# Window attention scores on TensorE: from masked 64-row query copies to 32-row matmuls on the queries in place

### What does this kernel compute?

```python
xn = _ln(x, norm1_g, norm1_b)
xs = jnp.roll(xn, (-SHIFT, -SHIFT), axis=(1, 2))
xw = xs.reshape(...).reshape(-1, N, C)                     # N = 49
q, k, v = split((xw @ qkv_w.T + qkv_b), 3, HEADS, HD)      # HEADS = 6, HD = 32
attn = jnp.einsum('bnhd,bmhd->bhnm', q * SCALE, k)         # the scores
attn = softmax(attn + rpb + mask, axis=-1)
out = jnp.einsum('bhnm,bmhd->bnhd', attn, v)
x = shortcut + roll(out @ proj_w.T + proj_b)
h = gelu(_ln(x, norm2_g, norm2_b) @ fc1_w.T + fc1_b)       # exact gelu
x = x + h @ fc2_w.T + fc2_b
```

### What does the change do?

Each head's scores become a matmul of its own: 32 rows, 49 stationary columns taken from `q_full` as it lies, 49 moving. Two heads of one tile write partitions 0 to 48 and 64 to 112 of one PSUM bank. For each window and product four matmuls follow each other instead of two, so 288 a stage instead of 144, each with its weight load. `spread_queries`, `q_heads`, their clearing and the semaphore `q_spread` are gone, and `s_full` counts four a pair of tiles. The ranks of all steps, the spare banks (`SPARE`) and the share of idle time filled with matmuls of zeros (`IDLE_SHARE`) have new values, and the first warm-up goes round all banks.

```diff
-IDLE_SHARE, SHORTEST_IDLE, WARM_LENGTH = 60, 500, 170
+IDLE_SHARE, SHORTEST_IDLE, WARM_LENGTH = 90, 500, 170
...
-TURN_START = (-163466, -123576, -89230, -38955, 11211, 44500, 119217, 141648)
+TURN_START = (-663191, -441902, -339685, -209086, -86387, 44974, 187202, 413027)
...
-    "spread_queries": ("dve", 3, 900, 927723),
...
-    "scores": ("pe", 6, 640, 236471), "biased": ("dve", 6, 480, 335834),
+    "scores": ("pe", 6, 640, 268686), "biased": ("dve", 6, 480, 578289),
...
     "scores": lambda s, i: [("scores", i - 1, s)] if i % 2 else
-                           [("spread_queries", min(i, 2), s), ("queries_keys_lo", 2 if i == 0 else 3, s)]
+                           [("queries_keys_lo", 2 if i == 0 else 3, s)]
                            + [("queries_keys_45_lo", 1, s)] * (i > 0),
...
-SPARE = {"nt": 2, "qk": 3, "ql": 1, "v": 3, "s": 2, "o": 2, "yt": 2, "ny": 2, "f": 3}
+SPARE = {"qk": 3, "ql": 1, "v": 3, "s": 2, "pt": 1, "o": 2, "pj": 2, "yt": 3, "ny": 3, "f": 3}
...
-        q_heads = [sb(f"q_heads{i}", [128, 2, NW, 2, NP], f16) for i in range(3)]
...
-            def window_scores(t, n, w, product):
+            def window_scores(t, n, half, w, product):
 
                 par, p = TURN[n]
                 tile, at = (2, CB * par) if p == PH - 1 else (par, CB * p)
-                r, win = slice(at, at + CB), slice(N * w, N * w + N)
+                r = slice(at + HD * half, at + HD * half + HD)
+                win, rows = slice(N * w, N * w + N), slice(NP * half, NP * half + N)
                 q_part, k = ((0, k_hi), (0, k_lo), (1, k_hi))[product]
-                queries = q_heads[tile][r, q_part, w].rearrange("p a n -> p (a n)")
-                return nc.tensor.matmul(bank("s", n, t)[:, win], queries,
+                return nc.tensor.matmul(bank("s", n, t)[rows, win], q_full[tile][r, q_part, win],
                                         k[tile][r, win], start=product == 0, stop=product == 2,
                                         skip_group_check=True)
...
-                    pe.wait_ge(q_spread, 3 * t + (1 if i == 0 else 3))
...
                     for product in range(3):
-                        one = window_scores(t, first, w, product)
-                        two = window_scores(t, second, w, product)
+                        lasts = [window_scores(t, n, half, w, product)
+                                 for half in range(2) for n in (first, second)]
                 if i % 2 == 1:
-                    one.then_inc(s_full, 1)
-                    two.then_inc(s_full, 1)
+                    for last in lasts:
+                        last.then_inc(s_full, 1)
...
-            def spread_queries(t, tile):
-
-                if tile == 2:
-                    dve.wait_ge(ql_lo, 2 * t + 1)
-                else:
-                    dve.wait_ge(qk_lo, 4 * t + tile + 1)
-                wait(dve, s_full, 2 * PH * t)
-                for half in range(2):
-                    last = dve.tensor_scalar(
-                        q_heads[tile][:, :, :, half, 0:N].rearrange("p a w n -> p (a w) n"),
-                        q_full[tile][:, :, :].rearrange("p a (w n) -> p (a w) n", n=N),
-                        vec[:, HEAD_MASK + half:HEAD_MASK + half + 1], None, ALU.mult)
-                last.then_inc(q_spread, 1)
```

More of the change, by code:

```diff
@@ L47 @@
 WARM_UPS = (26, 8)
-IDLE_SHARE, SHORTEST_IDLE, WARM_LENGTH = 60, 500, 170
+IDLE_SHARE, SHORTEST_IDLE, WARM_LENGTH = 90, 500, 170
 TURN = ((0, 0), (0, 1), (0, 2), (1, 1), (1, 0), (1, 2))
 LOOKAHEAD = 0.00106
-TURN_START = (-163466, -123576, -89230, -38955, 11211, 44500, 119217, 141648)
+TURN_START = (-663191, -441902, -339685, -209086, -86387, 44974, 187202, 413027)
 STEPS = {
[L66 to L73, removed]
-    "spread_queries": ("dve", 3, 900, 927723),
-    "values": ("pe", 2, 1640, -3854), "values_act": ("act", 2, 380, -164724),
-    "values_dve": ("dve", 2, 460, 595785),
-    "scores": ("pe", 6, 640, 236471), "biased": ("dve", 6, 480, 335834),
[L78 to L86, removed]
[4 rows of a table removed]
-    "hidden": ("pe", HT, 1660, -936247), "activate": ("act", 12, 942, -770033),
-    "hidden_lo": ("pool", 12, 890, -524720), "add_fc2_bias": ("pool", 2, 1200, -2049351),
-    "contract": ("pe", 3 * HT, 500, 416398), "contracted": ("dve", 3, 480, 577817),
@@ new lines @@
+    "statistics_1": ("dve", 4, 520, 1115234), "deviation_1": ("dve", 1, 900, -4456006),
+    "inverse_1": ("pool", 1, 1300, 1148608),
+    "normalise_1": ("pool", 4, 970, -1319636),
+    "to_channels_1": ("pe", 3, 340, -1037725),
+    "normed_hi_1": ("act", 3, 380, -1160829), "normed_lo_1": ("dve", 3, 480, 214081),
+    "queries_keys": ("pe", 2, 1660, -3914268), "queries_keys_45": ("pe", 2, 930, 783339),
+    "queries_keys_hi": ("act", 4, 470, -2246242), "queries_keys_lo": ("dve", 4, 540, 820260),
@@ new lines @@
+    "queries_keys_45_hi": ("act", 2, 470, 298423), "queries_keys_45_lo": ("dve", 2, 540, -42520),
+    "values": ("pe", 2, 1640, -345088), "values_act": ("act", 2, 380, -673856),
+    "values_dve": ("dve", 2, 460, 340878),
+    "scores": ("pe", 6, 640, 268686), "biased": ("dve", 6, 480, 578289),
+    "row_maxima": ("dve", 6, 480, 407834), "subtract_max": ("pool", 6, 800, 1353805),
+    "exponent": ("act", 6, 420, 112647), "row_sums": ("dve", 6, 480, 312264),
+    "inverse_sums": ("dve", 6, 120, 257784), "normalise": ("pool", 6, 800, -272264),
@@ new lines @@
+    "turn_probs": ("pe", 8, 290, -440084), "probs_first": ("act", 8, 420, -2236638),
+    "probs_second": ("dve", 8, 480, 457360),
+    "attend": ("pe", 8, 500, -1032255), "attended_hi": ("act", 2, 940, 406809),
+    "attended_lo": ("dve", 2, 1080, 689094),
+    "project": ("pe", 2, 1700, -2368961), "shortcut": ("pool", 2, 1200, -1829497),
+    "projected": ("dve", 3, 480, 296877),
[4 rows of a table added]
+    "hidden": ("pe", HT, 1660, -1697227), "activate": ("act", 12, 942, 283616),
+    "hidden_lo": ("pool", 12, 890, -622414), "add_fc2_bias": ("pool", 2, 1200, -1330113),
@@ L94 @@
+    "contract": ("pe", 3 * HT, 500, 682961), "contracted": ("dve", 3, 480, 666995),
 }
@@ L130 @@
     "queries_keys_45_lo": lambda s, i: [("queries_keys_45_hi", i, s)],
-    "spread_queries": lambda s, i: [("queries_keys_45_lo", 0, s) if i == 2 else
-                                    ("queries_keys_lo", i, s), ("scores", 5, s - 1)],
     "values": lambda s, i: [("normed_lo_1", 2, s), ("attend", 2 * NPAIR - 1, s - 1)],
@@ L418, in swin_block @@
         ql_full, ql_hi, ql_lo = sem("ql_full"), sem("ql_hi"), sem("ql_lo")
-        q_spread = sem("q_spread")
         v_full = sem("v_full")
@@ L620, in warm_up @@
                 pe.wait_ge(zeros_ready, 1)
-                for _ in range(count):
-                    nc.tensor.matmul(ps[:, BANKS - 1, 0:T], zeros[:, 0:128], zeros[:, :],
-                                     start=True, stop=True)
+                for n in range(count):
+                    nc.tensor.matmul(ps[:, n % BANKS if count > BANKS else BANKS - 1, 0:T],
+                                     zeros[:, 0:128], zeros[:, :], start=True, stop=True)
             def to_tokens_2(u, g):
@@ L924, in queries_keys_hi @@
                     act.wait_ge(bias_ready, 1)
-                wait(act, s_full, 2 * PH * t)
+                wait(act, s_full, 4 * PH * t)
                 act.activation(k_hi[i % 2][:, :] if i // 2 else q_full[i % 2][:, 0, :],
@@ L1054, in clear_pads @@
                     dve.memset(pads[:, :, :, N:NP], 0.0)
-                for pads in q_heads:
-                    dve.memset(pads[:, :, :, :, N:NP], 0.0)
             def statistics_1(t, g):
@@ L1218, in biased @@
                     dve.wait_ge(bias_table, 1 + t // PLAIN)
-                dve.wait_ge(s_full, 2 * PH * t + n // 2 * 2 + 2)
+                dve.wait_ge(s_full, 4 * PH * t + n // 2 * 4 + 4)
                 wait(dve, p_exp, 2 * PH * t + n + 1 - PH)
@@ L1268, in _ @@
                       "normed_lo_1": normed_lo_1, "queries_keys_lo": queries_keys_lo,
-                      "queries_keys_45_lo": queries_keys_45_lo, "spread_queries": spread_queries,
+                      "queries_keys_45_lo": queries_keys_45_lo,
                       "values_dve": values_dve,
```

### What does the profiler show before the change?

How to read it: one execution, slowest core, us unless ns; L and a number is a source line. 1 busy time by engine, 2 the same in 40 slices (tenths; PEclk the granted TensorE clock), 3 DMA queues, 4 the chain that set the end, 5 groups by cost and what they waited for, 6 DMA issues and landing times.

```text
span 417.5 us, 11998 instructions; the slowest of 8 cores (415.5 to 417.5 us)
## 1 busy us (share of the span) xinstructions
PE 380.3 (91%) x4407; PEld 255.0 (61%) x4407; DVE 320.6 (77%) x848; ACT 266.8 (64%) x564; POOL 278.0 (67%) x346
## 2 busy tenths in 40 slices
PE   5784964988799999999999999999999999999996
PEld 2663642764565766676667666766576657666553
DVE  6484599999896899789978997899489967945601
ACT  1531522436587848885787679676967696687490
POOL 6449065617739974997499749993994299657491
PEclk9688868898999999999999999999999999999999
DMA  7960100010000102001300130003000300010011
GB/s 189 301 215 2 58 2 1 2 55 7 2 2 3 59 30 89 3 21 42 117 2 2 59 117 2 3 2 119 0 4 2 117 2 2 3 59 2 19 40 59
DMA packets 5672, 18.93 MB, mean 45 GB/s; under 512 B 766, under 2 KB 2174, under 8 KB 5616
## 3 DMA queue, kind: packets, MB, share of 16 engines
q1 hardware_dynamic: 4544, 13.85, 10.0%
q10 hardware_dynamic: 1072, 4.32, 3.4%
HBM read 13.35 MB, written 4.82 MB: 44 GB/s over the span
## 4 chain that ended last, share of the span: by engine, by line
PE 67%; POOL 11%; DVE 9%; DMA 4%; issue 4%; SPq 2%; ACT 2%; ACTq 0%; POOLq 0%; DVEq 0%
PE ps L595 24%; PE ps L814 16%; PE ps L758 5%; PE ps L740 5%; DMA xs<-in_x_win 4%; PE ps L591 4%; PE ps L603 4%; PE ps L704 3%; PE ps L644 3%; POOL xtok L1338 3%; POOL h_lo L1367 2%; POOL xs L1359 2%; POOL rstd L1308 1%; POOL probs L1383 1%; PE ps L633 1%
## 5 line engine op out<-in xcount | busy, mean ns | idle before, releaser
L1367 POOL TENSOR_TENSOR h_lo<-gelu,h_hi 128x392 f16<-128x392 f32 x96 | 89.7, 941 | 22.0 <-ACT h_hi L967 20.0
L1383 POOL TENSOR_TENSOR probs<-expd,row_inv 128x392 f32<-128x392 f32 x48 | 39.5, 847 | 44.9 <-DVE row_inv L1245 44.9
L967 ACT ACTIVATE gelu<-ps,bias 128x392 f32<-128x392 f32 x96 | 63.2, 658 | 4.0 <-PE ps L595 3.9
L967 ACT ACTIVATE h_hi<-ps,bias 128x392 f16<-128x392 f32 x96 | 63.8, 664 | 0.0
L1359 POOL TENSOR_TENSOR xs<-xs,vec 128x784 f32<-128x784 f32 (+1 forms) x32 | 37.5, 1193 | 35.6 <-DMA xs<-in_x_win 35.6
L814 PE MATMUL ps<-h_hi,w_hi 128*128 128x392 f16 (+1 forms) x192 | 48.4, 336 | 0.3 <-POOL h_lo L1367 0.3
L814 PE MATMUL ps<-h_hi,w_lo 128*128 128x392 f16 (+1 forms) x192 | 47.5, 329 | 0.0
L814 PE MATMUL ps<-h_lo,w_hi 128*128 128x392 f16 (+1 forms) x192 | 47.5, 329 | 0.0
L1308 POOL TENSOR_TENSOR rstd<-var,power_sb 98x4 f32<-98x4 f32 (+1 forms) x25 | 29.9, 1196 | 20.5 <-DVE less L1091 20.4
L881 ACT ACTIVATE x_tok<-ps,shift,rstd 98x192 f32<-98x192 f32 x60 | 25.9, 510 | 23.3 <-POOL shift L1311 23.3
L704 PE MATMUL ps<-k_hi,q_heads 64*128 64x49 f16 x768 | 23.3, 188 | 18.0 <-issue 9.5
(11 more groups left out here) (150 smaller groups left out, 1061.2 us busy)
## 6 DMA issues: line engine op xcount, KB each, us to landing
xs<-in_x_win SPq DMA_DIRECT2D x8, 588.0 KB, 4.0
out_dram<-xs SPq DMA_DIRECT2D x7, 588.0 KB, 2.9
xtok<-in_x_tok ACTq DMA_DIRECT2D x6, 588.0 KB
score_bias<-in_mask SPq DMA_DIRECT2D x6, 196.0 KB, 13.2
xtok<-in_x_tok SPq DMA_DIRECT2D x1, 588.0 KB
out_dram<-xs SPq DMA_DIRECT2D x3, 196.0 KB, 1.9
stage<-in_w_fc SPq DMA_DIRECT2D x1, 576.0 KB, 17.6
stage_a<-in_w_a SPq DMA_DIRECT2D x1, 480.0 KB, 11.4
```

Of the source, the lines that this page charges most:

```text
L967: act.activation(tile, bank("f", i, m)[:, 0:T], ACT.Gelu, bias=bias[:, BF1 + j:BF1 + j + 1], scale=1.0 / W_SCALE).then_inc(done, 1)
L1367: pool.tensor_tensor(h_lo[par][:, j, :], gelu[:, i % HT, :], h_hi[par][:, j, :], ALU.subtract).then_inc(low_done, 1)
L1383: pool.tensor_tensor(probs[:, par, p].rearrange("p g b n -> p (g b) n")[:, :, 0:N], expd[:, n % PH, :].rearrange("p (w n) -> p w n", n=N), ...
```

### What were the times without the change?

| | before |
|---|---|
| median time | 419.8 us |
| profiled execution: time, span of its slowest core | 419.25 us, 417.5 us |
| TensorE (PE) busy | 380.3 us, 91% |
| VectorE (DVE) busy | 320.6 us, 77% |
| GpSimd (POOL) busy, ScalarE (ACT) busy | 278.0 us, 266.8 us |
| chain that ended last: PE, POOL, DVE | 67%, 11%, 9% |
| L1201, the masked query copies (DVE, 48 instructions) | 35.6 us, 796 ns each |
| of these in 0 to 50 us, in 50 to 100 us | 4.68 us, 10.62 us |
| L494, matmuls of zeros before a tile | 69, the last of them before 150 us |
| mean granted TensorE clock | 0.955 |

### Faster or slower?

Change in run time: -0.81%.

The changed kernel takes 416.37 us, the median of five runs (415.99 to 416.99), against 419.8 us of the kernel before beside it: a ratio of 0.9919 with a 95% interval of 0.989 to 0.9947. It is faster by 3.4 us, 0.8%.

What follows compares the result with a forecast made beforehand. VectorE was taken to bound the filling phase and TensorE the time from 120 us on. From 419.8 us, minus 7 for VectorE relief, plus 1 for the score matmuls, it forecast about 414 us, range 406 to 430.

Steps and rivals of the forecast that it cites:

- The relief of VectorE in the filling phase: Filling phase: of 15.3 us of masked copies in the first 100 us, a third to a half, 5 to 8 us, saved.
- Copies that lie where TensorE is the limit: From 120 us on, TensorE busy 39.69 of 40 us: taking the remaining copies off VectorE saves nothing.
- Four matmuls on four row groups: Score steps: four matmuls on disjoint row groups overlap like two, which take about 25 ns, with a little lost to weight loads.
- The 32-row form: Score steps on TensorE: 48 matmuls replace 24, costing 0 to 0.06 us a step, 0 to 3 us over 48 steps.
- The new order: Whole kernel: the new order of steps may move the time another 1 us either way.
- The strongest way to the other side: Score steps: 12.5 ns a matmul is TensorE's intake rate, 14.4 us more, kernel 429 us; chance of slower overall 0.32.

### Why was the prediction right in direction and range, and which term was mis-sized?

The measured time, 416.37 us (ratio 0.9919, 0.989 to 0.9947), lies in the range of 406 to 430 us, and the kernel is faster as forecast. The point was 414 us. The main cause of the gain is that VectorE's masked copies, 35.6 us in all, are gone from the phase in which the first stages fill the engines. With the copies alone taken out and the order of every engine kept, the kernel took 414.71 us against 420.15 us (ratio 0.9863, 0.9841 to 0.9884), 5.4 us less. The 32-row matmuls then take back 5.2 us (419.96 us, ratio 0.9989, 0.9973 to 1.0006), and a new order of steps brings 3.6 us (416.37 us; 2.9 us by the ratios, as the two ran on different chips).

By the traces, most of the copies' price was one copy. The page before gives a mean of 796 ns, but the median copy took 428 ns, and at 61 us each core had one of 6.9 to 7.2 us, during which GpSimd worked without a pause; the low f16 part of the keys stood behind it on VectorE, and TensorE waited 6.2 us for that on the slowest core. Without the copies the scores before it start 1.7 us earlier and those behind it 7.1 us (70.5 to 63.4 us), and 5.9 us of it lasts. In the new order with the copies put back, four cores had such a copy, of 5.3 us, and their filling phase ended 3.4 us later than that of the four cores without one. No run took out that copy alone.

- *The relief of VectorE in the filling phase is worth 5 to 8 us, 7 likely.* Right: 5.4 us. The size was a third to a half of the 15.3 us of copies in the first 100 us, as if each copy counted; that it fits is in part luck, since one copy made most of it. By the medians of eight cores the first stage ended 5.9 us earlier (153.6 to 147.7 us), and the next four stages took 172.6 us with and without copies.
- *Copies that lie where TensorE is the limit save nothing.* Right for the order that was there, by the same two 172.6 us. It is no law of the kernel: in the new order, copies put back right behind the low parts cost 28 us (437.13 against 409.24 us, both with 64-row matmuls), and TensorE then waits 13.5 us for VectorE's attention output on the slowest core. VectorE is busy only 30.77 of 40 us there in 200 to 240 us, so it is where the copies stand that costs, and not the sum of VectorE's work; another place was not tried.
- *Four matmuls on four row groups overlap as two did.* Right for the first eight groups: three groups of four start in 0.08 us, 27 ns a group, where a pair of 64-row matmuls took 25 to 27 ns. The Trainium skill, TensorEngine Tiling (Array Packing), Instruction Overhead, gives each matmul about 60 cycles of overhead, so that few moving columns cost as much as 60. By that figure a row group would take a new matmul every 25 ns (an estimate: 60 cycles at 2.4 GHz), and the trace agrees for the pairs and the first eight groups of four, not for the 33 ns of the later ones.
- *The 32-row form costs 0 to 3 us, 1 likely.* This is the step that failed, the mis-sized term. It costs 5.2 us under the old order. From 150 us on a step takes 0.51 us on average where it took 0.41, 2.9 us for the 30 steps; before 150 us the 18 steps take 11.6 us where they took 8.5. After the first 32 matmuls of a step the groups dissolve and one matmul starts every 8 ns, 33 ns for four. The form also brings single stalls of TensorE of 1.4 to 1.9 us on five of the eight cores. By phase (medians of eight cores) it adds 1.6 us in the filling phase (147.7 to 149.3 us), 2.5 us in the next four stages (172.6 to 175.1 us) and 1.0 us in the rest. The prediction had taken a step at the full clock and spread a small loss evenly over 48 steps.
- *The new order moves the time by 1 us either way.* Also mis-sized: 3.6 us. By the medians of eight cores most of it, 3.4 us, lies in the four stages after filling (175.1 to 171.7 us). In one stage of the changed kernel the MLP's second product is done in 6 blocks of matmuls instead of 8 and takes 9.6 us of TensorE's time instead of 10.2, and the idle time before the score steps is nearly gone (40.00 of 40 us busy in 200 to 240 us, 39.69 before). With 64-row matmuls and no copies the same new order saves only 1.5 us there (172.6 to 171.1 us), so part of the 3.4 us is that the 32-row form costs less in it.
- *The strongest way to the other side: TensorE takes one matmul per 12.5 ns, a step's starts spread over 0.60 us, 429 us.* Refuted in size: 48 starts spread over 0.36 us. Its idea, that the rate at which matmuls are taken and not their columns sets the pace, fits the even starts every 8 ns after the first 32, which is part of what the 32-row form costs.

The errors nearly cancel: 4.2 us too little for the 32-row form and 1.6 us too much for the relief stand against 3.6 us of new order left out, so the point missed by only 2.4 us, which is luck. A first pair of kernels, the new matmuls with the old ranks of the steps and the masked copies with the new ranks, took 465.77 and 484.98 us and decided nothing, as it changed the whole order of work.

What stays open: why matmuls start only every 8 ns after the first 32, and what ends the stalls of 1.4 to 1.9 us, for which the profile names no releaser. The trace points to the supply of instructions. The queue that brings them moved 46 packets where it moved 37, and TensorE has 5572 records where it had 4407. On the five cores that stall, and on no other, one of its packets lands during the stall, and TensorE goes on 1.4 to 1.6 us later. No run tested it. Nor was it tested how much of the 5.4 us is VectorE's time and how much the clock of the filling phase, 0.76 in 40 to 80 us before and 0.86 without the copies on the slowest cores.

### What carries over to other kernels?

Price a change stage by stage: taking 35.6 us off an engine that is busy 77% of the time was worth 5.4 us here, all of it in the filling phase. Look at the longest instruction of a group beside its mean: here one copy of 7 us in 48, stretched while GpSimd worked, was most of the price, and a VectorE copy from SBUF to SBUF that the critical path needs is better not placed beside a long run of GpSimd work. Doubling the count of short matmuls on the engine that is the limit is not free even when they overlap, so weigh it against the copies that it saves: 64-row matmuls without copies, whose scores are wrong, ran 5.5 to 7.1 us faster still, so another way to keep the two heads apart might be worth about as much. When the order of work comes from a search, hold it fixed in experiments (leave the step in the plan and make it do nothing), since moving its ranks to another list of steps cost 38 us or more (452.8 against 414.71 us for the same computation).

### What did the runs show of the hardware?

- A VectorE copy from SBUF to SBUF (128x784 f16, multiplied by a mask) takes 0.43 us when GpSimd is idle: 182 of 182 such copies. When GpSimd runs in the copy's first 0.43 us it is often stretched: 154 of 202 took more than 0.6 us, mostly 1.0 to 1.1 us. Where GpSimd's instructions followed each other without a gap for 9 us, the copy took 7.2 us and ended 0.2 us after them. VectorE's instructions that read PSUM did not stretch: the low parts of queries and keys took 576 to 628 ns throughout on the slowest core.
- Four matmuls of 32 rows and 49 columns, on four row groups, start within 27 ns, though each needs about 20 ns for its columns (an estimate: the MLP's matmuls of 392 columns start 0.16 to 0.17 us apart), and although two of them write one PSUM bank, on partitions 0 to 48 and 64 to 112. The Trainium skill, TensorEngine Tiling (Array Packing), Gotcha 1: PSUM Pressure, says that different row tiles cannot access one PSUM bank at the same time; one after the other, the two of one bank would need 40 ns a group, so for tiles on different partitions of the bank the trace says otherwise.
- In the first eight such groups in a row, 32 matmuls with 32 weight loads, the four start 3 to 4 ns apart and the groups follow every 27 ns; after that each matmul starts about 8 ns after the one before, 33 ns for four. With pairs of 64 rows the pace over a whole step of 12 pairs stays near 27 ns (0.30 us for 11 intervals).
- From the last start of a score step to the start of the next 128-row matmul TensorE takes 0.11 us behind 64-row matmuls and 0.12 us behind 32-row ones.
